# Later normalisation, denser gates and earlier turned states in the first slot of each chunk of a recurrent scan

### Which function is being tuned?

```python
# layer 0, second half: a recurrence over the 3136 tokens, 64 images at once
def step(yt, wx_t):
    yt = jax.nn.sigmoid(wx_t + yt @ Vt)
    return (yt, yt)
...
t = t + _L0_ffn_ref(_ln_t(t), ...)           # residual x1
# layer 1, first half, on n = _ln_c(x)
forget_gate = jax.nn.sigmoid(n @ Wf + bf + 2.0)
input_gate = jax.nn.sigmoid(n @ Wi + bi)
delta = jax.nn.softplus(n @ Wd + bd) * 0.1
Bx_r = Br * n_r - Bi_ * n_i ; Bx_i = Br * n_i + Bi_ * n_r
inp = delta * input_gate * Bx
h_r, h_i = (fg_r * (Ar*h_r - Ai*h_i) + inp_r, fg_i * (Ar*h_i + Ai*h_r) + inp_i)   # 16 times, from 0
x = x + concat(h_r, h_i)
```

### What does the change do?

In the first slot of a chunk (s == 0) the normalisation moves from steps 10 to 13 to steps 16 to 19, and with it its turning on TensorE (11 to 14 becomes 17 to 20) and the copies to XNT (12 to 15 becomes 18 to 21). The 16 gates, one a step at 16 to 31 before, stand at steps 21 to 31, three in two steps. The states of the next slot are turned at steps 11 to 14 instead of 17, 19, 21, 23. Two of ScalarE's squares move from steps 19 and 21 to 23 and 25. In the other three slots nothing changes, and no operation is added or removed.

```diff
--- before.py
+++ after.py
@@ -760,6 +760,18 @@
 
             n = size(j) // NO
             return [n * s + i for i in range(n) if i * K // n == k]
+
+        def normal_at(s):
+
+            return 16 if s == 0 else 10
+
+        def turned_at(s):
+
+            return (11, 12, 13, 14) if s == 0 else (17, 19, 21, 23)
+
+        def gates_at(s, k):
+
+            return [i for i in range(OS) if k == (21 + i * 11 // OS if s == 0 else K - OS + i)]
 
         def tokens(dram, b0, n, j):
             return dram[b0:b0 + n, j * TF:j * TF + size(j), :].rearrange("b t c -> t b c")
@@ -1157,12 +1169,12 @@
                                            scale=0.5).then_inc(u_sb, 1)
                     if conv and s == 0 and k in (1, 2, 3, 4):
                         residual(oc, k - 1)
-                    if conv and s + 1 < NO and k in (18, 20, 22, 24):
-                        residual(oc + 1, (k - 18) // 2)
+                    if conv and s + 1 < NO and k - 1 in turned_at(s):
+                        residual(oc + 1, turned_at(s).index(k - 1))
                     if prep and k in (1, 4, 7, 10):
                         keep_turned(j, s, k // 3)
-                    if conv and 10 <= k < 10 + NQ:
-                        q = k - 10
+                    if conv and 0 <= k - normal_at(s) < NQ:
+                        q = k - normal_at(s)
                         if q == 0:
                             act.wait_ge(rs_d, oc + 1)
                             wait(act, first_added, (oc - 1) * 16)
@@ -1184,8 +1196,8 @@
                     if scan and s == NO - 2 and k == 25:
                         act.wait_ge(mag_d, j + 1)
                         act.activation(sc_[0:size(j)], sa[0:size(j)], ACT.Tanh, scale=0.5).then_inc(th_d, 1)
-                    if conv and 12 <= k < 12 + NQ:
-                        q = k - 12
+                    if conv and 0 <= k - normal_at(s) - 2 < NQ:
+                        q = k - normal_at(s) - 2
                         act.wait_ge(n_ps, oc * NQ + q + 1)
                         wait(act, g_ps, oc * OS)
                         act.activation(XNT[:, Q * q:Q * q + Q, 0:tc].rearrange("c b t -> c (b t)") if tc == TF
@@ -1196,21 +1208,23 @@
                     if o is not None and k == 16:
                         needs(8)
                         act.activation(t2, t1, ACT.Square).then_inc(am, 1)
-                    if o is not None and k == 19:
+                    if o is not None and k == (23 if s == 0 else 19):
                         if conv:
                             act.wait_ge(bp, oc + 1)
                         wait(act, first_added, o * 16)
                         act.activation(f1[:, 0], t1, ACT.Square, bias=cols[0:tm, 2:3]).then_inc(am, 1)
-                    if o is not None and k == 21:
+                    if o is not None and k == (25 if s == 0 else 21):
                         needs(11)
                         act.wait_ge(am, o * NA + 6)
                         act.activation(t1, t2, ACT.Square, bias=cols[0:tm, 2:3]).then_inc(am, 1)
-                    if conv and k > K - OS:
-                        gate(oc, tc, k - (K - OS) - 1)
+                    if conv:
+                        for i in gates_at(s, k - 1):
+                            gate(oc, tc, i)
                     if conv and k == K - 3:
                         exponential(oc, tc, 0, OS // 2)
                 if conv:
-                    gate(oc, tc, OS - 1)
+                    for i in gates_at(s, K - 1):
+                        gate(oc, tc, i)
                     exponential(oc, tc, OS // 2, OS)
                     act.wait_ge(sp_d, oc * 3 + 2)
                     act.activation(Dl[0:tc], Dl[0:tc], ACT.Ln, bias=cols[0:tc, 0:1]).then_inc(sp_d, 1)
@@ -1292,19 +1306,18 @@
                         if k == 0:
                             pe.wait_ge(u_sb, (j - 1) * TF + tc)
                         turn_u(oc, k)
-                    if conv and s + 1 < NO and k in (17, 19, 21, 23):
-                        turn_u(oc + 1, (k - 17) // 2)
+                    if conv and s + 1 < NO and k in turned_at(s):
+                        turn_u(oc + 1, turned_at(s).index(k))
                     if prep and k in (0, 3, 6, 9):
                         turn_inputs(j, s, k // 3, oc)
-                    if conv and 11 <= k < 11 + NQ:
-                        if k == 11:
+                    if conv and 0 <= k - normal_at(s) - 1 < NQ:
+                        if k == normal_at(s) + 1:
                             if scan and s == NO - 2:
                                 pe.wait_ge(raw_d, j + 1)
                             if prep:
                                 pe.wait_ge(xt_sb, ((j + 1) * NO + s) * NQ + NQ)
-                        turn_normal(oc, tc, k - 11)
-                    if conv and k >= K - OS:
-                        i = k - (K - OS)
+                        turn_normal(oc, tc, k - normal_at(s) - 1)
+                    for i in gates_at(s, k) if conv else []:
                         if i % Q == 0:
                             pe.wait_ge(n_sb, oc * NQ + i // Q + 1)
                         wait(pe, g_sb, oc * OS + max(i - 2, 0))
```

### What does the profiler show before the change?

One profiled execution on the slowest core, in us unless ns is written; L12 is line 12 of the kernel. 1 busy time (PEld: TensorE's weight loads), 2 busy tenths in 40 slices (PEclk: granted clock), 3 DMA queues, 4 the chain that ended last, 5 costly groups with the idle time before them and its releaser, 6 DMA issues. The chain is left out here.

```text
span 12852.8 us, 223254 instructions
## 1 busy us (share of the span) xinstructions
PE 9377.5 (73%) x77110; PEld 6938.5 (54%) x77110; DVE 10198.6 (79%) x22621; ACT 9137.3 (71%) x21851; POOL 5260.0 (41%) x4855
## 2 busy tenths in 40 slices
PE   7888888888888888676767766767767675255554
PEld 5666666666666667454444544545444443133243
DVE  6777777777777777189999999999999999899900
ACT  6888888888888888377777777777777776477610
POOL 4444444444444444123232232222322222288866
PEclk9999999999999999666767767666667676677755
DMA  3333333333333333145455455455554554566544
GB/s 73 82 82 82 82 82 82 82 82 82 82 82 82 82 82 72 52 98 115 106 113 113 110 112 112 110 113 110 111 113 107 112 112 92 82 131 122 97 82 69
DMA packets 1451133, 1215.62 MB, mean 95 GB/s; under 512 B 65493, under 2 KB 1337368, under 8 KB 1399844
## 3 DMA queue, kind: packets, MB, share of 16 engines
q1 hardware_dynamic: 1290212, 653.81, 22.1%
q0 software_dynamic: 103232, 444.75, 18.9%
q10 hardware_dynamic: 56576, 102.79, 2.3%
HBM read 567.56 MB, written 325.32 MB: 69 GB/s over the span
## 5 line engine op out<-in xcount | busy, mean ns | idle before, releaser
L1282 PEld LDWEIGHTS s_pW<-s_XU,s_vh 128*128 128x128 f32 x6272 | 1434.0, 261 | 1694.8 <-ACT s_XU L1156 1427.4
L1282 PE MATMUL s_pW<-s_XU,s_vh 128*128 128x64 f32 x6272 | 1509.7, 334 | 802.3 <-ACT s_XU L1156 802.3
L1156 ACT ACTIVATE s_XU<-s_pW 128x64 f32<-128x64 f32 x3136 | 732.6, 234 | 1250.0 <-PE s_pW L1282 1230.8
L1311 PE MATMUL s_pG<-s_wg,s_XNT 128*128 128x384 f32 (+1 forms) x3200 | 1498.7, 556 | 10.7 <-ACT s_Z L1128 10.7
L414 ACT ACTIVATE KB<-pV,qkb 32x392 f32<-32x392 f32 x2048 | 1188.2, 580 | 25.7 <-PE pV L504 1.9
L254 POOL TENSOR_TENSOR SS<-SS,mx 128x784 f32<-128x784 f32 x512 | 768.8, 1502 | 798.6 <-DVE mx L347 798.4
L1172 ACT ACTIVATE s_f<-s_X,s_nmr,s_rst 128x128 f32<-128x128 f32 (+1 forms) x1600 | 653.8, 484 | 399.6 <-POOL s_nmr L862 399.6
L262 POOL TENSOR_TENSOR XR<-XR,pbias 112x512 f32<-112x512 f32 x448 | 570.4, 1273 | 672.3 <-DMA XR<-in_x_dram 672.3
L466 ACT ACTIVATE XH<-XR,nm,rs 112x128 f32<-112x128 f32 x1792 | 731.3, 482 | 112.0 <-POOL nm L273 103.6
L512 PE MATMUL pS<-KB,QT 128*64 128x196 f32 x8192 | 793.7, 336 | 0.0
L358 DVE RECIPROCAL rc<-pO 128x16 f32<-128x16 f32 x512 | 131.4, 257 | 805.5 <-PE pO L555 805.5
(11 more groups left out here) (261 smaller groups left out, 28667.5 us busy)
## 6 DMA issues: line engine op xcount, KB each, us to landing
XL<-in_x_dram SPq DMA_DIRECT2D x64, 1568.0 KB, 12.6
XR<-in_x_dram SPq DMA_DIRECT2D x64, 1568.0 KB, 18.4
x_dram<-XR SPq DMA_DIRECT2D x64, 1568.0 KB, 8.0
xh_dram<-XH SPq DMA_DIRECT2D x64, 1568.0 KB, 8.1
e_X<-out_dram SPq DMA_DIRECT2D x64, 1568.0 KB, 15.7
s_XQ<-xh_dram ACTq DMA_DIRECT2D x384, 256.0 KB, 4.6
s_X<-x_dram POOLq DMA_DIRECT2D x96, 1024.0 KB, 8.0
s_BX<-s_Dl POOLq DMA_DIRECT2D x96, 1024.0 KB, 7.0
```

The costliest lines, as they stand in the source:

```text
L1156: act.activation(XU[j % 2][:, t, :], pW[t // R % 2][:, B * (t % R):B * (t % R) + B], ACT.Tanh, scale=0.5).then_inc(u_sb, 1)
L1282: pe.matmul(pW[t // R % 2][:, B * (t % R):B * (t % R) + B], vh[:], before, start=False, stop=True, skip_group_check=True).then_inc(z_ps, 1)
L1311: pe.matmul(pG[i % 3][0:tc, 0:3 * C], XNT[:, i, 0:tc], wg[:], start=True, stop=True).then_inc(g_ps, 1)
```

### What were the times without the change?

| what | us |
|---|---|
| median of three runs | 12855.47 (12839.8 to 12862.8) |
| profiled execution, its own time | 12854.65 |
| its span | 12852.8 |
| DVE busy | 10198.6 (79%) |
| PE busy | 9377.5 (73%) |
| ACT busy | 9137.3 (71%) |
| POOL busy | 5260.0 (41%) |

### What was predicted before the run?

VectorE was taken to set the pace in the scan stage; 5.5 us more waiting less about 2.0 given back made +3.5 us x 25 = +88 us, so 12,943 us, range 12,850 to 13,040; slower 0.72.

### What happened to the run time?

Run time went up by 1.4%.

The kernel after takes 13,041.69 us (median of four runs, 13,028.3 to 13,046.92) against 12,856.58 us (four runs, 12,839.8 to 12,862.8): ratio 1.0143, 95% interval 1.013 to 1.0156. That is 185 us slower, where 88 us were forecast and the range ended at 13,040.

A forecast was written before the change was run, and what follows sets the result against it.

The forecast's parts named there:

- ScalarE's idle 8.14 us: Step 10 of a chunk's first slot, before: statistics come late, ScalarE stands still 8.14 us, and this costs VectorE nothing.
- strongest way to the other side: Following slots: ScalarE and TensorE, freed of 8.14 us, run ahead and cut later waits, about -2 us a chunk, 12,805 us.
- The square between two quarters of the normalisation: First slot, step 16: ScalarE's square needs VectorE's L1044, so normalisation ends at 8225.7 against 8220.46; VectorE waits 5.5 us.
- The turned states at steps 11 to 14: First slot: the four may hold ScalarE back further, so VectorE's wait is 5.5 us "or more"; no size of their own.
- What is given back: VectorE's waits for ScalarE's squares at L1064 and L1066: with both on time in the first slot, about 2.0 us.
- the net of +3.5 us a chunk: Scan stage: VectorE's added wait of 5.5 us less about 2.0 given back, x 25 chunks = +88 us.

### Why the direction was right and the size was wrong

**Where the time went.** The change costs 185 us, 172 of them in the scan stage, because ScalarE, at step 12 of a chunk's first slot, must wait 9.87 us for the store of the buffer (X2) that its residual is to overwrite. That makes the normalisation late, and VectorE, which sets the pace, waits 11.85 us for it before its product s_BX in each of about 24 chunks. Over the stage VectorE's wait before s_BX grew from 60.5 to 328.9 us (+268), and its waits for two squares shrank from 95.4 + 41.5 to 38.2 + 18.4 us (-80). With the turned states alone put back to steps 17, 19, 21, 23 the store wait was gone, the wait before s_BX was 5.03 us, and the kernel took 12,877 us against 12,847 of the kernel before.

**ScalarE's idle 8.14 us: right in the first slot, too low for the whole chunk.** The prediction read that the wait for the scale at step 10 cost VectorE nothing, as the normalised data came 0.5 us before VectorE wanted it, and that the normalisation must not end later than it did. For s_BX in the first slot that held. But the idle time was worth something further on. With the turned states put back and the square of step 16 moved to step 20, ScalarE waits 3.67 us for the scale, VectorE's waits for the two later squares fall from 136.9 to 66.1 us, and the scan stage is 85 us shorter than before. The prediction had this as its strongest way to the other side, ending at 12,805 us; the way opened, to 12,778 us, once nothing held the normalisation back any more. No run separates what of it comes from the later normalisation, the denser gates and the later squares.

**The square between two quarters of the normalisation: right, but not in the kernel as changed.** The prediction said that ScalarE's square of step 16 needs what VectorE computes in L1044 (L1056 after) and so puts the end of the normalisation 5.2 us past the moment at which VectorE wants it. With the turned states put back, the square waits 3.96 us for L1056 and VectorE waits 5.03 us before s_BX, where the forecast's sum had 5.5. With the square at step 20 as well, VectorE waits 0.20 us and the kernel takes 12,778 us, 69 us less than the kernel before. In the changed kernel the longer store wait covers this one: the square starts there with no wait.

**The turned states at steps 11 to 14: the step that failed.** The prediction gave them no price of their own: it let VectorE wait 5.5 us "or more", since they "may hold ScalarE back further". What the residual's destination waits for is not in it. The diff has no new wait, but an old one stands in the residual: three X2 buffers, so the residual of group oc+1 needs the store of group oc-2. Before, it came 12.1 us after the store had landed (8227.39 against 8210.29 + 5.0); after, ScalarE is there 9.9 us before the store lands. It takes both moves: with the turned states moved alone 0.8 us were left to spare (8209.85 against 8204.06 + 5.0), because the wait for the scale and half of the normalisation still stood ahead of the residual; with everything but the turned states moved it was 5.8 us (8208.75 against 8197.95 + 5.0). So alone the two cost 45 us and 30 to 40 us, together 185. The sum can be followed in rows: from step 12 to step 16 ScalarE takes 8303.09 - 8284.38 = 18.7 us after, and 8197.35 - 8193.19 = 4.2 us with the turned states put back. Of the 14.5 us more, 9.87 are the store and 4.7 the residuals and the waits for TensorE around them. ScalarE would have waited 2.88 + 3.96 = 6.8 us for the scale and for L1056 anyway, and the normalisation no longer has a residual of 0.6 us in it: 14.5 - 6.8 - 0.6 = 7.1 us, where VectorE's wait grew by 11.85 - 5.03 = 6.8. The 4.7 us alone would by this sum have vanished in those 6.8 us, so it is the store that cost. It is confirmed from the other side: with the add ahead of the store cut to one token row of 128, so that the store landed some 5.1 us sooner against ScalarE, and the program order kept, the wait before s_BX fell by 3.6 us, 82 us over the stage, and the time to 12,896 us (41 us of that are VectorE's wait for the shortened add itself); and with the turned states moved alone, where ScalarE reaches step 12 after the store has landed, no store wait appears and the cost is 45 us.

**What is given back: direction right, too small.** Forecast were 2.0 us a chunk at the two squares, measured 80 / 24 = 3.3 us after, and (95.4 + 41.5 - 48.1 - 21.3) / 24 = 2.8 us with the turned states put back. In the changed kernel the squares are on time not only in the first slot but also in the slot behind it (its waits for them, 48.8 and 32.8 us in these two slots before, are 0 and 5.8 us), since ScalarE now enters that slot 3.9 us ahead of VectorE (8333.92 against 8337.77) where it was 1.2 us behind. This term alone would have made the forecast worse, as it points the other way: the net of +3.5 us a chunk that was forecast was +1.2 in the kernel without the turned states' move (30 us in 25 chunks), and is +7.4 with it. In the former another 17 us over the stage came back at VectorE's wait for the residual's DMA (193.9 to 176.7 us), which the forecast's sum left out.

**What stays open.** No run took the store wait away completely with the turned states at steps 11 to 14; that its price is 6.8 us a chunk rests on the rows above and on the partial shift of the store. Nor do the runs separate the later normalisation, the denser gates and the later squares, or tell why the stage behind the scan is 12 to 16 us longer in every changed trace than in the one of the kernel before.

### What carries over to other kernels?

When work is moved earlier in an engine that runs its program in order, list all that each moved instruction waits for, the release of the buffer it writes too, and hold the old spare time of each against the time gained, that of waits moved away from in front of it too: here 12 us to spare turned into 9.9 us of waiting. A wait that blocks an in-order engine costs what stands behind it, so ask which later result the engine that sets the pace wants next. And an instruction that depends on that engine is dear in the middle of a sequence that the engine waits for: moved out, the same rearrangement turned from 30 us slower to 69 us faster.

### What did the runs show of the hardware?

A small DMA behind a large one completed with the large one. In the run with the shortened add, the 8 KB add was issued at 8200.24, half a microsecond behind a 1,024 KB add of x1 into another buffer:

```profile
s_X<-x_dram POOLq DMA_DIRECT2D x1, 1024.0 KB, 8.1
out_dram<-s_X SPq DMA_DIRECT2D x1, 1024.0 KB, 5.0
...
s_X<-s_Wv POOLq DMA_DIRECT2D x1, 8.0 KB, 7.9
```

It took 7.9 us to land, at about 8208.1, and VectorE got the large add's data at 8207.84. The median of all 24 such adds is the same 7.9 us:

```profile
s_X<-s_Wv POOLq DMA_DIRECT2D x24, 8.0 KB, 7.9
```

With 1,024 KB in its place it had taken 13.1 us, so a 128th of the bytes saved 5.2 us and not 10. The Trainium skill, page "DMA: Bandwidth & Descriptors", section "Queues, rings and completion order", states, in its passage on DMAs that SyncE and ScalarE issue, that the semaphore increment is a strongly ordered write, which lands only after every earlier write of that DMA engine, across its queues. The two adds here were issued by GpSimd. Their trace agrees: the small add's signal came 0.3 us after the end of the large one. It would look the same if the small add's bytes merely stood behind the large one's, which no run tells apart.
